# Four weight buffers instead of two in the feed-forward stage of a transformer layer

### What does this kernel compute?

```python
def ffn(x, W1, b1, W2, b2):          # W1: 4096 x 1024, W2: 1024 x 4096
    Wq1 = _quantize(W1)              # clip(round(W / (mean|W| + 1e-5)), -1, 1)
    Wq2 = _quantize(W2)
    h = jax.nn.relu(jnp.einsum('bsd,fd->bsf', x, Wq1) + b1)
    return jnp.einsum('bsf,df->bsd', h, Wq2) + b2

x = x + _layernorm(attention(_layernorm(x)))     # x: 2 x 8192 x 1024
x = x + _layernorm(ffn(_layernorm(x), W1, b1, W2, b2))
```

### Which lines change?

The weight tiles of each phase get four buffers, used in turn. The two further ones are the halves of `kband_sb` for W1 and of `vband_sb` for W2. Sizes, order and number of the loads and matmuls stay.

```diff
@@ -819,6 +819,10 @@
 
         ffn_transposes(0)
         ffn_q = []
+        w1s = [(w1t_sb[:, 0:1024], w1t[0]), (w1t_sb[:, 1024:2048], w1t[1]),
+               (kband_sb[:, 0:1024], kband[0]), (kband_sb[:, 1024:2048], kband[1])]
+        w2s = [(w2t_sb[:, 0:1024], w2t[0]), (w2t_sb[:, 1024:2048], w2t[1]),
+               (vband_sb[:, 0:1024], vstage[0]), (vband_sb[:, 1040:2064], vstage[1])]
         for tt in range(TT):
             fs = (tt % 2) * 8
             if tt + 1 < TT:
@@ -829,18 +833,17 @@
                         ffn_q.pop(0)()
                 elif fc in (8, 16) and ffn_q:
                     ffn_q.pop(0)()
-                wsl = fc % 2
-                wv = w1t_sb[:, wsl * 1024:(wsl + 1) * 1024]
+                wv, wb = w1s[fc % 4]
                 O("sync", lambda e, fc=fc, wv=wv: e.dma_start(
                     out=wv, in_=wq1_d[fc, :, :, :].rearrange("p c f -> p (c f)")),
-                  reads=[wq1], writes=[w1t[wsl]], dma=True)
+                  reads=[wq1], writes=[wb], dma=True)
                 ua = oa_ps[:, (fc % 2) * 512:(fc % 2 + 1) * 512]
                 for dc in range(8):
                     O("tensor", lambda e, fc=fc, dc=dc, fs=fs, wv=wv, ua=ua: e.matmul(
                         ua, wv[:, dc * 128:(dc + 1) * 128],
                         fm_sb[:, (fs + dc) * 512:(fs + dc + 1) * 512],
                         start=(dc == 0), stop=(dc == 7)),
-                      reads=[w1t[wsl], fm[fs + dc]], writes=[oa[fc % 2]])
+                      reads=[wb, fm[fs + dc]], writes=[oa[fc % 2]])
                 O("vector", lambda e, fc=fc, ua=ua: e.tensor_scalar(
                     qu_sb[:, fc * 512:(fc + 1) * 512], ua,
                     b1_sb[:, fc:fc + 1], 0.0, ALU.add, ALU.max),
@@ -850,11 +853,10 @@
                     (1, 0): (oa_ps[:, 0:512], oa[0]), (1, 1): (oa_ps[:, 512:1024], oa[1]),
                     (1, 2): (op_ps[:, 0:512], op), (1, 3): (op_ps[:, 512:1024], op)}
             for fc in range(32):
-                wsl = fc % 2
-                wv = w2t_sb[:, wsl * 1024:(wsl + 1) * 1024]
+                wv, wb = w2s[fc % 4]
                 O("sync", lambda e, fc=fc, wv=wv: e.dma_start(
                     out=wv, in_=wq2_d[fc * 128:(fc + 1) * 128, :]),
-                  reads=[wq2], writes=[w2t[wsl]], dma=True)
+                  reads=[wq2], writes=[wb], dma=True)
                 for ts in range(4):
                     for eh in range(2):
                         pa, pb = pmap[(eh, ts)]
@@ -862,7 +864,7 @@
                             pa, qu_sb[:, fc * 512 + ts * 128: fc * 512 + (ts + 1) * 128],
                             wv[:, eh * 512:(eh + 1) * 512],
                             start=(fc == 0), stop=(fc == 31)),
-                          reads=[qu, w2t[wsl]], writes=[pb])
+                          reads=[qu, wb], writes=[pb])
             for ts in range(4):
                 def make_ln4(tt=tt, ts=ts):
                     def emit_ln4():
```

### What did one profiled run look like?

How to read it: one execution, slowest core, us unless ns; L and a number is a source line. 1 busy time by engine, 2 the same in 40 slices (tenths; PEclk the granted TensorE clock), 3 DMA queues, 4 the chain that set the end, 5 groups by cost and what they waited for, 6 DMA issues and landing times.

```text
span 3691.8 us, 39913 instructions; the slowest of 8 cores (3669.7 to 3691.8 us)
## 1 busy us (share of the span) xinstructions
PE 2482.9 (67%) x10122; PEld 845.7 (23%) x10122; DVE 762.4 (21%) x1294; ACT 1451.7 (39%) x2401; POOL 587.0 (16%) x1508
## 2 busy tenths in 40 slices
PE   1457666666784657776677766677777767677773
PEld 0123222222331112222122211122222222222221
DVE  2320122111100131112211223322210030313121
ACT  1122222222234537674676764777777600000000
POOL 0000111111122222112111222222211110100001
PEclk9767787888895567777787877888888789999997
DMA  5454444444322223332343442444532323333334
GB/s 174 126 134 103 120 127 129 129 128 122 99 86 68 74 57 102 99 105 76 88 115 99 123 127 79 121 132 130 142 96 58 71 69 107 105 112 104 105 106 142
DMA packets 434255, 395.79 MB, mean 107 GB/s; under 512 B 308593, under 2 KB 308593, under 8 KB 434034
## 3 DMA queue, kind: packets, MB, share of 16 engines
q1 hardware_dynamic: 371058, 248.22, 26.2%
q0 software_dynamic: 26112, 77.89, 6.0%
q10 hardware_dynamic: 36864, 67.13, 5.9%
HBM read 277.51 MB, written 84.15 MB: 98 GB/s over the span
## 4 chain that ended last, share of the span: by engine, by line
PE 41%; DMA 20%; ACT 12%; issue 10%; DVE 7%; POOL 5%; SPq 3%; ACTq 1%; POOLq 0%; DVEq 0%
PE oa_ps L703 13%; DMA kfm<-kevac_sb 6%; PE oa_ps L591 5%; PE sc_ps L667 5%; PE oa_ps L839 5%; DMA w2t_sb<-wq 4%; ACT expT_sb L687 4%; PE op_ps L667 3%; DMA xb_sb<-x_batch 2%; PE op_ps L743 2%; POOL expT_sb L692 2%; ACT kevac_sb L687 2%; DMA w1t_sb<-wq 2%; PE sc_ps L421 2%; PE sc_ps L861 2%
## 5 line engine op out<-in xcount | busy, mean ns | idle before, releaser
L687 ACT ACTIVATE expT_sb<-sc_ps 128x1024 bf16<-128x1024 f32 x581 | 575.9, 1036 | 159.2 <-PE sc_ps L667 123.4
L703 PE MATMUL oa_ps<-expT_sb,vband_sb 128*65 128x512 bf16 (+13 forms) x1710 | 521.4, 394 | 143.9 <-POOL expT_sb L692 101.3
L667 PE MATMUL sc_ps<-qu_sb,kband_sb 64*128 64x512 bf16 (+13 forms) x1710 | 336.0, 410 | 139.1 <-ACT expT_sb L687 81.8
L573 PE MATMUL sc_ps<-fm_sb,wA_sb 128*128 128x512 bf16 x1024 | 259.3, 414 | 154.5 <-ACT kevac_sb L578 154.5
L687 ACT ACTIVATE kevac_sb<-op_ps 128x1024 bf16<-128x1024 f32 x283 | 293.5, 1037 | 112.9 <-PE op_ps L667 99.2
L591 PE MATMUL oa_ps<-wB_sb,fm_sb 128*128 128x512 bf16 x1024 | 261.4, 420 | 98.2 <-ACT vstage_sb L597 81.8
L839 PE MATMUL oa_ps<-fm_sb,w1t_sb 128*128 128x512 bf16 x1024 | 248.1, 392 | 112.8 <-DVE qu_sb L844 50.4
L703 PE MATMUL oa_ps<-kevac_sb,vband_sb 128*65 128x512 bf16 (+13 forms) x850 | 258.8, 392 | 62.6 <-POOL kevac_sb L692 46.3
L890 ACT ACTIVATE rstd_sb<-aggr_sb,eps_sb 128x1 f32<-128x1 f32 x16 | 4.7, 295 | 659.1 <-DVE aggr_sb L888 659.1
L861 PE MATMUL sc_ps<-w2t_sb,qu_sb 128*128 128x512 bf16 x512 | 194.7, 380 | 72.8 <-DMA w2t_sb<-wq 67.9
L681 ACT ACTIVATE expT_sb<-sc_ps 128x224 bf16<-128x224 f32 (+12 forms) x548 | 190.7, 357 | 129.4 <-PE sc_ps L667 36.5
(11 more groups left out here) (89 smaller groups left out, 2276.9 us busy)
## 6 DMA issues: line engine op xcount, KB each, us to landing
vband_sb<-vtm SPq DMA_DIRECT2D x160, 260.0 KB, 3.8
kband_sb<-kfm SPq DMA_DIRECT2D x160, 256.0 KB, 2.8
xb_sb<-x_batch SPq DMA_DIRECT2D x64, 512.0 KB, 4.5
qscr_sb<-w1T ACTq DMA_DIRECT2D x128, 256.0 KB, 3.7
qscr_sb<-w2T ACTq DMA_DIRECT2D x128, 256.0 KB, 3.7
w1t_sb<-wq SPq DMA_DIRECT2D x128, 256.0 KB, 2.6
w2t_sb<-wq SPq DMA_DIRECT2D x128, 256.0 KB, 2.6
vtm<-vstage_sb POOLq DMA_DIRECT2D x64, 260.0 KB, 2.4
```

The costliest lines, as they stand in the source:

```text
L573: O("tensor", lambda e, kc=kc, dc=dc, fs=fs, pa=pa: e.matmul(pa, wA_sb[:, dc * 1024 + kc * 128: dc * 1024 + (kc + 1) * 128], fm_sb[:, (fs ...
L667: sl=sl, qoff=qoff, pp=pp: e.matmul(pp[:, h2 * 512 + qoff:(h2 + 1) * 512], kband_sb[64 * h2: 64 * h2 + 64, sl * 1024 + (kb % 8) * 128: sl ...
L687: O("scalar", lambda e, pp=pp, ee=ee: e.activation(ee, pp, AF.Exp, scale=0.125), reads=pbufs, writes=ebufs)
L703: sp=(kb == nkb - 1): e.matmul(oa_ps[0:65, h2 * 512 + qoff:(h2 + 1) * 512], vband_sb[:, sl * 1040 + (kb % 8) * 130 + h2 * 65: sl * 1040 + ...
```

### How long did it take before?

| what | value |
|---|---|
| time before, median of two runs | 3710.42 us (3686.56 and 3734.28) |
| profiled execution, its own time | 3693.38 us |
| its span (slowest core, core 6) | 3691.8 us |
| mean granted TensorE clock of the cores | 0.819 to 0.827 |
| matmuls busy | 2482.9 us, 67% of the span |
| VectorE, ScalarE, GpSimd busy | 762.4, 1451.7, 587.0 us |
| first matmul of the first phase (L839) to the last of the second (L861) | 2974.2 to 3642.8 us |
| loads of W1 and W2 tiles | 128 each, 256 KB, 2.6 us from issue to landing |

### Faster or slower?

Faster: a run takes 3.5% less time than it did.

| | before | after |
|---|---|---|
| median of the runs | 3692.94 us (10 runs) | 3579.8 us (11 runs) |
| ratio after / before | | 0.9652, 95% interval 0.9614 to 0.9689 |
| profiled execution, own time | 3693.38 us | 3542.17 us |
| span of its slowest core | 3691.8 us (core 6) | 3540.6 us (core 1) |
| start of the first to start of the last matmul of the feed-forward stage | 2974.2 to 3642.8: 668.6 us | 2971.9 to 3492.3: 520.4 us |

The change makes the kernel faster by 3.5%, some 129 us of 3,693 (115 to 143 by the interval). The profiled execution of after is at the short end of its runs. The ratio leaves out executions in which the cores of one die ran longer at a lower clock, and the median of 3579.8 us holds them.

A forecast was written before the change was run, and what follows sets the result against it. The prediction took the weight tile's round trip to bound the feed-forward stage, with TensorE ending last after the change. Between savings of 180 less 15 us (full clock) and 64 us (0.81), it took about 70: 3,693 to 3625 us, range 3540 to 3670.

The forecast's parts named there:

- What bounds the stage: Feed-forward stage, two buffers: the round trip of the weight tile sets about 2.4 us a step, not TensorE.
- The saving at full clock: Feed-forward stage at granted clock 1.00: 0.7 us x 256 steps = 180 us saved, less some 15 us.
- steps at the low clock that follows an idle stretch: Feed-forward steps already running at the low clock after idling: some 15 us off the 180 us saving.
- a term that the forecast named and put at nothing: First feed-forward phase: normalisation steps on VectorE still break into it; no cost was given.
- TensorE's waits at the entries to two of the four blocks: Four entries to the first matmul phase, where TensorE waits for the layer norm: said to stay as they are.
- The clock: Feed-forward stage without gaps: granted 0.81 for most of it, parts at full clock; saving about 70 us.
- The risk that the forecast saw: Feed-forward stage: taking the gaps out may bring the clock down to 0.81, saving about 64 us against 180 us.
- The way to the other side: Eight cores' weight loads contend for memory; with the lower clock a step takes 2.6 us: 3,745 us; slower by over 2%: 0.03.

### Why the forecast had the direction right and the size too small

**The main cause.** The kernel gained 3.5% because the loads of the weight tiles are issued earlier. With two buffers a 256 KB tile, 2.6 us from issue to landing, was asked for only when the step two back was done, and had one step of 1.73 us to hide behind; two steps took 4.79 us. With four they take 3.45 us, the matmuls' own time. With four buffers but the loads held back to the old moment, the kernel took 0.9989 of the time before (0.9944 to 1.0033): all of the gain gone. With three buffers it took 0.962 (0.9551 to 0.9688): all of the gain there.

**What bounds the stage: right.** The forecast called the feed-forward stage bound by the round trip of the weight tile and not by TensorE, at about 2.4 us a step. The waits for W2 tiles, 67.9 us, are gone, and those for W1 tiles fell from 39.7 to 6.9 us. The two waits that the profile names for tiles make 107.6 us, and the stage gave 148.2 us: a pair is shorter by 1.34 us, of which the list shows only a part, because the modelled end of a matmul lies 0.16 us past the start that the next one could have had, and because 26 waits of the first phases, 33.3 us together, were put down to VectorE and came every other step, like those of the tiles (50.4 us in 27 waits, less one of 17.1 us at the entry to the stage). The rhythm of the steps, and not the sum of the named waits, gave the right size.

**The saving at full clock: right to within a tenth, in part by luck.** The forecast took 0.7 us a step for 256 steps, less 15 us for steps at the low clock that follows an idle stretch, so 165 us. The rhythm gives 0.67 us x 256 = 171 us, and the profiled executions 148 us. Three terms make up nearly all of the 23 us between. TensorE now waits for VectorE at the deferred layer norms, seven waits of 21.7 us together, most of them 3.26 us; in the kernel before six such places cost some 0.8 us each beyond the rhythm, so that is about 17 us, a term that the forecast named and put at nothing. At the 1.2 GHz level a step's matmuls take 3.45 us, more than the 2.4 us of the old rhythm, so a step there gains nothing; 10 steps' worth of matmuls ran at it after the change and 8 before, which makes about 9 us (10 x 1.7 less 8 x 1.05), where the forecast had 15. The other way, TensorE's waits at the entries to two of the four blocks fell from 18.5 to 13.5 us. These shares are estimates from the two traces; no run took VectorE's part away.

**The clock: wrong, and the step that failed.** The forecast took the granted clock to fall to 0.81 for most of the stage once the gaps were out, and so cut the saving from 165 to about 70 us, to 3625 us; the measured saving is some 129 us. In the profiled execution after the change TensorE was busy for 46 us on end at 1.00, and no core was granted 0.81 anywhere in the stage. Over windows of 100 us the slowest core was granted 0.86 to 0.97, the low ones where TensorE had stood idle at the entry to a block or behind a layer norm. The 0.81 came from one stretch of one core of one profile (280 to 290 us, core 6), read as a law for gapless work. A second stretch of the same core, which the forecast had before it, already spoke against that: from 1060 to 1070 us it was busy without a gap at 1.00. The same profile of before, asked for all cores, has core 0 at 1.00 and busy 47.5 of the 50 us from 275 to 325, and cores 2, 3, 6 and 7 at 0.81. With fractional weights in place of ternary ones the four buffers took 0.9577 (0.9503 to 0.9651), and the gapless stretches were granted 1.00.

The risk that the forecast saw was real all the same. With four buffers for W2 alone, two of the eight cores of the profiled execution were granted 0.81 for about half of the stage. A second phase took 66.9 us there at 0.81 and 55.0 at 1.00, both without a gap, and the stage some 614 us in place of 581. It stood there in a first phase that had kept its gaps as well (0.81 from 3060 to 3070 us, with TensorE busy 8.3 of the 10 us). So the low clock does come over this stage in some executions, on a pair of cores; what was wrong is that taking the gaps out brings it, on all cores and for most of the stage. How much of it lies in the executions of the changed kernel that were not profiled is not known.

The Trainium skill, page TensorE: Matmul & The Clock Gate, Part 1, tells of a peak-current limit of 13/16 for a whole die once three of its cores run dense matmuls. Here the measurement differs: all four cores of a die ran the stage side by side at 1.00 in their gapless stretches, from 3060 to 3095 us, and where 0.81 was granted from 275 to 325 us it stood on pairs of cores, cores 0 and 1 say, with core 2 of the same die at 1.00. The level itself agrees: 0.81, and eight matmuls in 2.1 us in place of 1.73.

**The way to the other side: did not come.** Eight cores asking for tiles faster were to stretch every load and, with the low clock, bring 3,745 us. The slowest core took in 155 to 165 GB/s in gapless stretches in place of 107, and its median load still landed after 2.5 to 2.6 us (2.5 to 2.8 us on the others, against 2.6 before).

**What stays open.** Why a pair of cores is at times granted 0.81 is not settled: in the second pass of the Q projection, in the attention, and in one execution of the kernel with four buffers for W2 alone in the changed stage itself.

### What carries over to other kernels?

Count the buffers from the round trip: from the end of the step that frees a buffer to the start of the step that uses it again 3.06 us passed here (4.79 less 1.73), so one step of 1.73 us could not cover it and two could, and the third buffer brought all that four did. A pair of steps with one longer and one shorter wait for a load was the mark of a double buffer too short by one step here, and the saving was read better from the distance between pairs than from the sum of the waits. Before a clock from one stretch is used for another, look at the same stretch on all cores: here core 0 of the same profile stood at 1.00 in the stretch that gave the 0.81. And ask what a faster engine runs into next: VectorE's layer norms, nearly free before, took back about 17 us.

### What did the runs show of the hardware that was not expected?

- In the same 50 us, on the same code and the same die, core 1 was granted 0.81 and core 2 1.00, both with TensorE busy nearly all the time (192 matmuls against 212). The cores at 0.81 in this stretch came in pairs: 0 and 1 in the profile of after, 2 and 3 and 6 and 7 in that of before, and 4 and 5 in that of the kernel with four buffers for W2 alone.
- One core did the same gapless phase of 256 matmuls at both levels in one execution: 66.9 us at 0.81 and 55.0 us at 1.00, about 150 us apart.
- Loads of 256 KB landed after 2.6 us at 107 GB/s per core, and after 2.5 to 2.8 us (medians by core) at about 150 GB/s per core, on eight cores at once.
- Freed of its gaps, TensorE kept 1.00 in the profiled executions with ternary and with fractional weights alike; at the border of two blocks, where it had just stood idle, it was granted 0.88 and then 0.78 over 10 us each, and 1.00 again in the next 10.
